# Turning only four state blocks per half and forming the four combinations behind the turn, with the head and the piece differences laid out anew

## The chip, the cores and the metric

The kernel runs on one core of one Trainium2 chip. The metric is the device time of one execution in microseconds (us). TensorE (PE in the profile) does matrix products and transposes, VectorE (DVE), ScalarE (ACT) and GpSimd (POOL) do elementwise work, SyncE (SP) issues the DMAs. SBUF is the on-chip memory, PSUM the memory that TensorE writes, eight banks of 128x512 numbers of 32 bit.

## The reference

A layer norm and a ReLU turn x (2048x256) into a state; five steps of a gated graph network follow on a 0/1 adjacency matrix A (2048x2048); a second, smaller graph layer ends it.

```python
h = relu(layernorm(x)); state = h
for _ in range(5):
    a_in  = A   @ (state @ in_W.T  + in_b)
    a_out = A.T @ (state @ out_W.T + out_b)
    a = concat([a_in, a_out, state])
    r = sigmoid(a @ r_W.T + r_b); z = sigmoid(a @ z_W.T + z_b)
    h_hat = tanh(concat([a_in, a_out, r * state]) @ h_W.T + h_b)
    state = (1 - z) * state + z * h_hat
x = x + tanh(state @ o1_W.T + o1_b) @ o2_W.T + o2_b
```

## The kernel before, in words

The state is kept turned (features on the partitions) in `state_t`, in four chunks of 512 nodes, worked on in the order 2, 0, 3, 1 (line 51). A and its transpose lie in SBUF as fp8 numbers, cut into tiles.

**The products with A** use Winograd's seven-product scheme. The state is cut into blocks L11, L12, L21, L22 (two halves of the nodes by two halves of the features), A into X11 to X22. Four combinations of state blocks (S1 to S4) and four differences of A's pieces (T1 to T4) are needed beside them. `product` (line 1447) multiplies one left piece, split into a high and a low f16 part in `Lp`, by one piece of A. Step 0 does without the scheme: it has 16 plain sums, the groups 0 to 15 (`group0`, line 1392). The T pieces are made meanwhile on VectorE, 64 instructions of 128x1024 fp8 (`build`, line 998), and step 1 is the first to use them.

**A step** (t = 1 to 4) has the products for the first 1024 nodes, chunks 0 and 1, the products for the others, chunks 2 and 3 (lines 1683 to 1714). In a chunk TensorE does six gates of 18 matmuls. For each gate VectorE adds two terms in PSUM (`add_degrees`, lines 1069 and 1070), ScalarE applies the sigmoid or tanh (line 602), and VectorE updates the state (lines 1076 to 1096). All engines go through their instructions in the order written down.

**From one step to the next** the new state has to become left pieces. For each half of the nodes (h = 0 when chunks 2 and 0 are done, h = 1 when all are), the S combinations are formed on `state_t` in the turned form: for h = 0 on GpSimd (`combine_state`, lines 419 to 431), for h = 1 on VectorE (lines 1106 to 1116). Then seven blocks are turned by TensorE, four 128x128 transposes each (`turn_left`, line 1552; TURNS, line 56), 14 blocks in a step; each is split by one ScalarE and one VectorE instruction (lines 615 and 1101). Nine turns stand between the gates of chunks 2 and 3 (TURN_AT, line 62), five between the products of the next step (lines 1687 to 1694). The first of them follow P1, P5 (each the front four tiles) and P2 of the next step.

**The head** (until about 45 us) loads weights, x and A by SP's queue, in this order; the biases come as columns of single numbers, two of them behind the first four tiles of A (lines 362 to 369). x is normalised by VectorE (line 892), ScalarE (line 501, chunk 1) and GpSimd (line 412, chunk 2, four tiles and then a clamp). ScalarE casts A's 16 tiles to fp8 (`cast`), TensorE turns them (`turn_adj`), VectorE takes them out (line 885). `bias_sums` (line 1359) is 48 matmuls of one column.

**Group 0 to 11**: between their matmuls stand turns of A and of x at places written as (group, matmul) in TURN_ADJ_AT and TURN_X_AT. When the last turn of x (turn_x(7)) is taken, VectorE folds A's columns, 16 instructions (line 898); ScalarE sums each (line 522), and copies groups 4 to 7 to SBUF in between (`park_sum`, line 525; groups 6 and 7 wait for the parks of 4 and 5). The largest degree goes through one matmul at (8, 4) (line 1427) and scales everything behind. `split_uv0` (line 1022) splits the 16 sums; chunks 0 and 1 stand between groups 11 and 12, and the first turn of the state waits for all 16 splits (line 1559).

## Time and profile before

| | |
|---|---|
| median of 3 runs | 1140.58 us (1137.49 to 1143.01) |
| profiled execution | 1137.12 us, span of the core 1135.3 us |
| mean granted TensorE clock | 0.983 |
| matmul instructions | 5574 |

The table's last line counts TensorE's instructions; the profile's page gives the busy time of each engine over the whole span, so it is an average over stages. For each stage the timelines show what an engine did and what ended its waits.

### The profile page before, as it was taken

The numbers are of one execution on the slowest core, as the hardware profiler recorded it, in microseconds if no ns is written. First come the engines' busy times: TensorE is split into PE (matmuls) and PEld (weight loads), VectorE is DVE, ScalarE is ACT, GpSimd is POOL, SyncE is SP. The second block draws the span as 40 slices with busy tenths as digits, with TensorE's granted clock in tenths as the row PEclk, the third lists the DMA queues.
The fourth block names the chain that finished last, engine by engine and source line by source line (L and its number), as shares of the span: only waits on it lengthen the run. The fifth ranks groups of instructions, "written<-read, shape, count | busy, mean of one in ns | idle before, by whom it ended". The sixth has DMA issues, their size and how long they took to land.

```text
span 1135.3 us, 13445 instructions
## 1 busy us (share of the span) xinstructions
PE 1093.5 (96%) x5574; PEld 550.0 (48%) x5574; DVE 665.5 (59%) x989; ACT 371.7 (33%) x557; POOL 107.7 (9%) x94
## 2 busy tenths in 40 slices
PE   7899999799899799999999999999999999999897
PEld 6654444354444345454444545444454544444466
DVE  6568867977467715752652575274257426416776
ACT  4856323032223123332222332232233223222354
POOL 1417300200000002000000200000020000003000
PEclk9799999999999899999999999999999999999998
DMA  9740000000000000000000000000000000003002
GB/s 348 267 155 1 1 1 1 1 1 1 1 1 1 1 1 1 1 1 1 1 1 1 1 1 1 1 1 1 1 1 1 1 1 1 1 1 117 0 1 76
DMA packets 11004, 27.99 MB, mean 25 GB/s; under 512 B 2368, under 2 KB 6080, under 8 KB 8896
## 3 DMA queue, kind: packets, MB, share of 16 engines
q1 hardware_dynamic: 10944, 27.14, 6.6%
q8 instruction: 44, 0.72, 0.3%
q14 instruction: 16, 0.13, 0.0%
HBM read 25.04 MB, written 2.10 MB: 24 GB/s over the span
## 4 chain that ended last, share of the span: by engine, by line
PE 73%; DVE 19%; ACT 4%; DMA 1%; SPq 1%; issue 1%; DVEq 0%
PE psum L1487 33%; PE psum L1505 26%; PE psum L1401 7%; DVE psum L1070 3%; DVE psum L1069 3%; ACT psum L602 2%; PE psum L1587 2%; DMA bcol<-L_gnn_out_b_dram 1%; ACT work L602 1%; DVE state_t L1088 1%; DVE psum L1095 1%; DVE state_t L1096 1%; DVE psum L1076 1%; DVE work L1081 1%; ACT work L609 1%; PE psum L1724 1%
## 5 line engine op out<-in xcount | busy, mean ns | idle before, releaser
L1505 PE MATMUL psum<-work,W 128*128 128x512 f16 x2160 | 474.1, 380 | 2.2 <-DVE work L1027 2.2
L1505 PEld LDWEIGHTS psum<-work,W 128*128 128x128 f16 x2160 | 212.1, 98 | 254.6 <-issue 3.3
L1487 PE MATMUL psum<-Xu,Lp 128*128 128x512 fp8e4 x896 | 197.9, 381 | 7.0 <-DVE Xu L1005 7.0
L1487 PE MATMUL psum<-Xv,Lp 128*128 128x512 fp8e4 x896 | 197.3, 379 | 0.0
L1487 PEld LDWEIGHTS psum<-Xu,Lp 128*128 128x128 f16 x896 | 88.1, 98 | 113.4 <-DVE Xu L1005 7.5
L602 ACT ACTIVATE psum<-psum,gate_b,inv 128x512 f32<-128x512 f32 x80 | 60.1, 751 | 243.0 <-DVE psum L1070 243.0
L1487 PEld LDWEIGHTS psum<-Xv,Lp 128*128 128x128 f16 x896 | 87.8, 98 | 103.0
L1069 DVE SCALAR_TENSOR_TENSOR psum<-work,c_gate,psum 128x512 f32<-128x512 f16 x120 | 89.7, 747 | 23.0 <-PE psum L1505 23.0
L435 POOL TENSOR_TENSOR work<-work 128x512 f32<-128x512 f32 x16 | 20.8, 1301 | 768.1 <-ACT work L548 768.1
L1070 DVE SCALAR_TENSOR_TENSOR psum<-work,c_gate,psum 128x512 f32<-128x512 f16 x120 | 90.7, 756 | 4.2
L1042 DVE TENSOR_TENSOR work<-psum,work 128x512 f32<-128x512 f32 x16 | 11.1, 691 | 133.9 <-PE psum L1487 133.9
L1052 DVE SCALAR_TENSOR_TENSOR work<-work,u_scale 128x512 f16<-128x512 f32 x48 | 36.1, 751 | 83.4 <-ACT work L579 83.4
L548 ACT ACTIVATE work<-psum 128x512 f32<-128x512 f32 x64 | 38.1, 595 | 128.0 <-PE psum L1487 128.0
L579 ACT ACTIVATE work<-work,u_scale 128x512 f16<-128x512 f32 x48 | 34.6, 722 | 104.5 <-DVE work L1042 58.4
L602 ACT ACTIVATE work<-psum,gate_b,inv 128x512 f32<-128x512 f32 x40 | 31.1, 777 | 99.6 <-DVE psum L1070 99.6
L1401 PE MATMUL psum<-Xu,Lp 128*128 128x512 fp8e4 x256 | 60.3, 386 | 2.6 <-issue 2.6
L1401 PE MATMUL psum<-Xv,Lp 128*128 128x512 fp8e4 x256 | 56.3, 379 | 0.0
L1088 DVE SCALAR_TENSOR_TENSOR state_t<-work,state_t 128x512 f32<-128x512 f32 x40 | 28.2, 706 | 33.8 <-ACT work L602 33.8
L1081 DVE SCALAR_TENSOR_TENSOR work<-psum,k_scale,work 128x512 f16<-128x512 f32 x40 | 30.0, 750 | 30.2 <-ACT work L609 30.2
L1076 DVE TENSOR_TENSOR psum<-psum,state_t 128x512 f32<-128x512 f32 x40 | 28.0, 699 | 32.8 <-ACT psum L602 32.8
L1095 DVE TENSOR_TENSOR psum<-psum,work 128x512 f32<-128x512 f32 x40 | 28.0, 699 | 32.8 <-ACT psum L602 32.8
L1101 DVE SCALAR_TENSOR_TENSOR Lp<-psum,Lp 128x512 f16<-128x512 f32 x56 | 36.6, 683 | 15.6 <-ACT Lp L615 15.6
(172 smaller groups left out, 922.2 us busy)
## 6 DMA issues: line engine op xcount, KB each, us to landing
work<-adj_dram SPq DMA_DIRECT2D x16, 1024.0 KB, 7.7
Xv<-x_dram SPq DMA_DIRECT2D x8, 256.0 KB, 7.9
Xv<-x_dram SPq DMA_DIRECT2D x4, 512.0 KB, 8.1
out_dram<-Xv SPq DMA_DIRECT2D x8, 256.0 KB, 2.0
...
```

The costliest lines, as they stand in the source:

```text
L548: nc.scalar.activation(scratch[:, slot, :], what, ACT.Copy).then_inc(ready, 1)
L602: nc.scalar.activation(dst, b, ACT.Tanh if q == H else ACT.Sigmoid, bias=gate_b[:, u:u + 1], scale=inv[:, q:q + 1]).then_inc(gate_on, 1)
L1069: link(nc.vector.scalar_tensor_tensor(b, deg[:, 0, cols], c_gate[:, u, 0:1], b, ALU.mult, ALU.add))
L1070: nc.vector.scalar_tensor_tensor(b, deg[:, 1, cols], c_gate[:, u, 1:2], b, ALU.mult, ALU.add).then_inc(gate_biased, 1)
L1076: nc.vector.tensor_tensor(b, b, state_t[:, f, chunk_of(ORDER[K % CHUNKS])], ALU.mult).then_inc(rs_ready, 1)
L1081: nc.vector.scalar_tensor_tensor(s_reset[:, LO, f, :], gate_bank(K % CHUNKS, f), k_scale[:, 0:1], s_reset[:, HI, f, :], ALU.mult, ALU.subt ...
L1088: nc.vector.scalar_tensor_tensor(st, zt[:, f, :], 1.0, st, ALU.subtract, ALU.mult).then_inc(dve_chain, 1)
L1095: link(nc.vector.tensor_tensor(h, h, zt[:, f, :], ALU.mult))
L1101: nc.vector.scalar_tensor_tensor(Lp[:, LO, piece, 4 * h:4 * h + 4, :], bank[TURN_BANKS[i]].rearrange("p (t n) -> p t n", n=P), STATE_SCALE ...
L1401: last = mm(bank[b], Lp[:, part, left, t, :], moving(d, p, 2 * q + j, t), start=(i == 0), stop=(i == 31))
L1487: last = mm(bank[SET_BANKS[d][b]], Lp[:, part, piece, i, :], moving(d, p, right, i), start=(fresh and i == 0 and part == HI), stop=(i == H ...
L1505: last = mm(b, W16[:, wp, q, k, m * P:(m + 1) * P], src, start=(first and i == 0 and j == 0), stop=(final and i == len(kts) - 1 and j == 2))
```

## The change

Only the blocks L11, L12, L22, L21 of each half are turned (BASES, 8 turns a step in place of 14); the combinations are formed on VectorE from the turned blocks in PSUM, four of the blocks (L21 of the first half; L12, L22, L21 of the second) are first copied to SBUF by ScalarE (`copy_base`). No combination is left on GpSimd. Six turns stand in chunks 2 and 3, two behind P2 of the next step. In the head the biases are loaded as rows right behind the weights, turned by one transpose and copied by ScalarE; the normalised x is already scaled by 1024, the clamp moves into the operations that read it, GpSimd normalises two tiles and ScalarE six; the order of casts, parks and turns is laid out anew. The matmul of the largest degree moves from (8, 4) to (7, 4), the last turn of x from (4, 28) to (4, 20), and VectorE does low_combined(2) behind first_state(7) in place of ahead of it. Of the 64 builds 16 move to GpSimd: 12 once 8 splits of step 0 are done, 4 behind the second add_c22 of step 1. VectorE's other 48 are dealt out anew (25 until chunk 0, none in the chunks of step 0, 12 behind chunk 1, 11 in step 1's first products). Cut to its core:

```diff
 G = len(GATES)
 RZ_BANKS = [(6, 7), (4, 5)]
 
-TURNS = [(0, L11), (0, L12), (0, L22), (0, S1), (0, S3), (0, S2), (0, S4),
- (1, L12), (1, L22), (1, L11), (1, S1), (1, S3), (1, S2), (1, S4)]
-TURN_BANKS = [0, 1, 2, 3, 0, 1, 2, 3, 0, 4, 5, 4, 5, 4]
-NT = len(TURNS)
-COMBS = [S1, S3, S2, S4]
-TURN_AT = {(2, 0): (0, 1), (2, 1): (2, 3), (2, 2): (4, 5), (2, 3): (6,), (3, 1): (7, 8)}
+BASES = [(0, L11), (0, L12), (0, L22), (0, L21), (1, L12), (1, L22), (1, L11), (1, L21)]
+BASE_BANKS = [0, 1, 2, 3, 3, 0, 4, 5]
+NB = len(BASES)
+LEFTS = [(0, L11), (0, L12), (0, L22), (0, S1), (0, S2), (0, S3), (0, S4),
+ (1, L12), (1, L22), (1, L11), (1, S1), (1, S2), (1, S3), (1, S4)]
+NT = len(LEFTS)
+COMB_SLOT = {S1: 0, S2: 1, S3: 3, S4: 2}
+COMBS = [S1, S2, S3, S4]
+BASES_AT = {(2, 0): (0, 1), (2, 1): (2, 3), (3, 1): (4, 5)}
+COPIES_AT = {(2, 1): (3,), (3, 1): (4, 5)}
+COMBS_AT = {(2, 1): (S1,), (2, 2): (S2, S3, S4)}
+LEFTS_AT = {(2, 0): (0, 1), (2, 1): (2,), (2, 2): (3, 4), (2, 3): (5,), (3, 0): (6,), (3, 1): (7, 8)}
...
 
 SPLITS0 = [0, 1, 2, 3, 8, 9, 10, 11, 6, 7, 4, 5, 12, 13, 14, 15]
 
-TURN_ADJ_AT = {(0, 8): 4, (0, 22): 5, (1, 4): 6, (1, 14): 7, (1, 26): 8, (2, 8): 9, (2, 22): 10,
-       (3, 2): 11, (3, 14): 12, (3, 26): 13, (4, 8): 14, (4, 20): 15}
-TURN_X_AT = {(1, 20): 0, (2, 14): 1, (2, 28): 2, (3, 8): 3, (3, 20): 4, (4, 2): 5, (4, 14): 6, (4, 28): 7}
-SPREAD_AT = {(9, 0): (0, 1), (9, 16): (2, 3), (10, 0): (4, 5), (10, 16): (6, 7)}
+TURN_ADJ_AT = {(0, 8): 4, (0, 22): 5, (1, 2): 6, (1, 12): 7, (1, 24): 8, (2, 2): 9, (2, 14): 10, (2, 26): 11,
+       (3, 6): 12, (3, 20): 13, (4, 2): 14, (4, 12): 15}
+TURN_X_AT = {(1, 18): 0, (1, 30): 1, (2, 8): 2, (2, 20): 3, (3, 0): 4, (3, 12): 5, (3, 26): 6, (4, 20): 7}
+SPREAD_AT = {(8, 16): (0, 1), (9, 0): (2, 3), (9, 16): (4, 5), (10, 0): (6, 7)}
+DEG_TOP_AT = (7, 4)
 
 COLUMNS = [c * PER_CHUNK + k for c in ORDER for k in range(PER_CHUNK)]
 ROWS = [0, 1, 2, 3, 8, 9, 10, 11, 4, 5, 6, 7, 12, 13, 14, 15]
...
+    for i, src in enumerate((in_b, out_b, r_b, z_b, h_b, o1_b)):
+        sp.dma_start(bias_rows[FT * i:FT * i + FT, :], src.rearrange("(m p) -> m p", p=P)).then_inc(biases_loaded, 16)
...
         if i >= STAGING:
             sp.wait_ge(adj_cast, i - STAGING + 1)
         sp.dma_start(a_in[:, i % STAGING, :], rows[it // 2, it % 2]).then_inc(adj_loaded[i % STAGING], 16)
-        if i == STAGING - 1:
-            for s, b in enumerate((in_b, out_b)):
-                sp.dma_start(bcol[:, s, :], b.rearrange("(k p) -> p k", p=P)).then_inc(bcol_loaded, 16)
-        if i == STAGING + 3:
-            for q, src in enumerate((r_b, z_b, h_b)):
-                sp.dma_start(gate_b[:, 2 * q:2 * q + 2],
-                             src.rearrange("(m p) -> p m", p=P)).then_inc(biases_loaded, 16)
-            sp.dma_start(o1b[:, :], o1_b.rearrange("(m p) -> p m", p=P)).then_inc(biases_loaded, 16)
...
+        nc.gpsimd.tensor_scalar(xs[:, j, :], xs[:, j, :], mv[:, j, 0:1], rstd0[:, j:j + 1],
+                                ALU.subtract, ALU.mult).then_inc(h0_pool, 1)
+    def build(kinds):
...
+        p, d = 1, 1
+        for k in kinds:
...
+                    pool.wait_ge(sum0_done, 16)
+                    ins = nc.gpsimd.tensor_tensor(piece[T1], piece[X12], piece[X11], ALU.subtract, saturate=False)
+                elif k == T3:
+                    ins = nc.gpsimd.tensor_tensor(piece[T3], piece[X22], piece[X12], ALU.subtract, saturate=False)
+                elif k == T2:
...
+                else:
...
+                if k in (T3, T2):
+                    ins.then_inc(pool_chain, 1)
+                elif i == 3:
+                    ins.then_inc(x_built[2 * p + d], 1)
...
-    first_norm(2)
+    first_norm(8)
+    first_norm(9)
     pool.wait_ge(c_ready, 1)
     for i in range(TILES):
...
-    combine_state(0)
+    pool.wait_ge(uv0_split, EARLY)
...
+    build((T3, T2, T4))
...
                 add_c22(set_no(t, p, d))
-        if t < STEPS - 1:
-            combine_state(t)
+            if t == 1 and p == 0:
+                build((T1,))
...
+    def copy_base(t, i):
+        h, piece = BASES[i]
+        act.wait_ge(turned, NB * t + i + 1)
+        if i == 3:
+            if t >= 1:
+                act.wait_ge(c22_added, set_no(t, 1, 1) + 1)
+        else:
+            act.wait_ge(left_split, NT * t + 7)
+        slot = {L21: 3, L22: 0, L12: 2}[piece]
+        nc.scalar.activation(scratch[:, slot, :], bank[BASE_BANKS[i]], ACT.Copy).then_inc(base_copied, 1)
...
+        h, piece = LEFTS[i]
+        if piece in COMBS:
+            act.wait_ge(comb_dve, 8 * t + 4 * h + COMBS.index(piece) + 1)
+        else:
+            act.wait_ge(turned, NB * t + BASES.index((h, piece)) + 1)
+        nc.scalar.activation(Lp[:, HI, piece, 4 * h:4 * h + 4, :], left_source(i), ACT.Copy,
...
+    take_biases()
     park_combined(1)
     cast(0)
-    first_norm(1)
+    cast(1)
+    first_norm(4, 8)
+    first_norm(10, 12)
     first_left(0)
-    park_combined(2)
-    cast(1)
     first_left(2)
     cast(2)
...
+    park_combined(2)
     first_left(1)
     first_left(3)
     cast(4)
...
-        if i in (2, 8, 14):
-            park_sum(4 + (2, 8, 14).index(i))
+        if i == 7:
+            park_sum(4)
+        elif i == 13:
+            park_sum(5)
         sum_column(n)
+    park_sum(6)
...
         split_left(0, i)
     for t in range(1, STEPS):
+        act.wait_ge(left_split, NT * t)
         keep_p1(t, 0, 0)
...
         if t < STEPS - 1:
+            copy_base(t, 7)
...
     BUILD = [(d, p, k, i) for d, p, kinds in
-             ((1, 0, (T3, T2, T4)), (0, 0, PIECES), (1, 0, (T1,)), (1, 1, (T3, T2, T4)),
-              (0, 1, PIECES), (1, 1, (T1,))) for k in kinds for i in range(4)]
+             ((1, 0, (T3, T2, T4)), (0, 0, PIECES), (1, 0, (T1,)), (0, 1, PIECES))
...
-    def combine_state(t):
...
-        nc.vector.tensor_tensor(scratch[:, 0, :], l21, l22, ALU.add).then_inc(comb_dve, 1)
-        nc.vector.tensor_tensor(scratch[:, 1, :], l11, l21, ALU.subtract).then_inc(comb_dve, 1)
...
-        nc.vector.tensor_tensor(scratch[:, 2, :], scratch[:, 0, :], l11, ALU.subtract).then_inc(comb_dve, 1)
-        dve.wait_ge(comb_dve, 4 * t + 3)
...
+    def combine_left(t, h, piece):
+        base = 8 * t + 4 * h
+        block = {k: bank[BASE_BANKS[BASES.index((h, k))]] for k in (L11, L12, L22, L21)}
+        if piece == S1:
+            dve.wait_ge(base_copied, 4 * t + (1 if h == 0 else 4))
+            dve.wait_ge(turned, NB * t + (3 if h == 0 else 8))
...
+                ins = nc.vector.tensor_tensor(scratch[:, 0, :], block[L22], scratch[:, 3, :], ALU.add)
...
+                dve.wait_ge(left_split, NT * t + 7)
+                ins = nc.vector.tensor_tensor(scratch[:, 0, :], block[L21], scratch[:, 0, :], ALU.add)
+        elif piece == S2:
+            dve.wait_ge(comb_dve, base + 1)
+            ins = nc.vector.tensor_tensor(scratch[:, 1, :], scratch[:, 0, :], block[L11], ALU.subtract)
+        elif piece == S3:
+            dve.wait_ge(base_copied, 4 * t + (1 if h == 0 else 4))
+            dve.wait_ge(comb_dve, base + 1)
+            ins = nc.vector.tensor_tensor(scratch[:, 3, :], block[L11], scratch[:, 3, :], ALU.subtract)
+        else:
+            dve.wait_ge(comb_dve, base + 2)
+            if h == 0:
+                ins = nc.vector.tensor_tensor(scratch[:, 2, :], block[L12], scratch[:, 1, :], ALU.subtract)
+            else:
+                dve.wait_ge(base_copied, 4 * t + 3)
+                ins = nc.vector.tensor_tensor(scratch[:, 2, :], scratch[:, 2, :], scratch[:, 1, :], ALU.subtract)
+        ins.then_inc(comb_dve, 1)
+    def finish_left(t):
+        combine_left(t, 1, S1)
+        split_left(t, 9)
+        combine_left(t, 1, S2)
+        split_left(t, 10)
+        combine_left(t, 1, S3)
+        split_left(t, 11)
+        combine_left(t, 1, S4)
+        split_left(t, 12)
+        split_left(t, 13)
...
-                if K < 4:
-                    build(1)
             if t < STEPS - 1:
-                for i in TURN_AT.get((pos, n), ()):
-                    split_left(t, i)
+                here = LEFTS_AT.get((pos, n), ())
+                for i in here:
+                    if LEFTS[i][1] not in COMBS:
+                        split_left(t, i)
+                for k in COMBS_AT.get((pos, n), ()):
+                    combine_left(t, 0, k)
+                for i in here:
+                    if LEFTS[i][1] in COMBS:
+                        split_left(t, i)
         if final:
             split_heads()
...
-    build(3)
+    build(4)
...
-    build(2)
+    build(6)
...
-    build(4)
+    build(5)
...
-    build(3)
+    build(5)
...
-    build(4)
+    build(5)
...
-        build(1)
     for i in range(12, 16):
-        build(4)
+        build(3)
         split_uv0(i)
...
-    combine_state(0)
-    for i in range(9, NT):
-        split_left(0, i)
+    finish_left(0)
...
+    pe.wait_ge(biases_loaded, 16 * 6)
+    nc.tensor.transpose(bank[1][:, 4 * UNITS:4 * UNITS + 6 * FT], bias_rows,
+                        ident[0:6 * FT, 0:6 * FT]).then_inc(biases_turned, 1)
     combine(1)
...
-    turn_own_w(0)
     pe.wait_ge(rwt_ready, 3)
     turn_adj(0)
+    turn_adj(1)
     bias_sums()
+    turn_own_w(0)
+    turn_adj(2)
     turn_own_w(1)
     turn_own_w(2)
-    for i in range(1, 4):
-        turn_adj(i)
+    turn_adj(3)
...
-        turn_left(t - 1, 9)
-        turn_left(t - 1, 10)
+        turn_left(t - 1, 6)
+        turn_left(t - 1, 7)
         product(t, 0, 1, "P1", FRONT)
-        turn_left(t - 1, 11)
         product(t, 0, 1, "P5", FRONT)
-        turn_left(t - 1, 12)
         product(t, 0, 1, "P2", FRONT)
-        turn_left(t - 1, 13)
```

## Rows read from the trace of the kernel before

**Rows 1.** Page part 1: busy time of an engine, its share of the span, instructions.
```profile
PE 1093.5 (96%) x5574; PEld 550.0 (48%) x5574; DVE 665.5 (59%) x989; ACT 371.7 (33%) x557; POOL 107.7 (9%) x94
```

**Rows 2.** Waits of TensorE: us in total, times, longest.
```profile
PE psum L1364 <- DMA bcol<-L_gnn_out_b_dram: 3.4, 1, 3.4
```

**Rows 3.** Timeline of SP's queue: start, us, DMA issued.
```profile
14.54 0.43 SPq L364 DMA_DIRECT2D bcol<-L_gnn_in_b_dram  x1
```

**Rows 4.** Timeline of TensorE, head: start, us, what [idle before <-releaser].
```profile
37.83 1.95 PE L1343 MATMUL psum<-ident,Xu 128*128 128x128 f32 x8
...
39.57 2.26 PE L1387 MATMUL psum<-ident,Xv 128*128 128x128 f16 x24
...
44.44 3.48 PE L1401 MATMUL psum<-Xu,Lp 128*128 128x512 fp8e4 x8 [2.61 <-issue]
```

**Rows 5.** Timeline of ScalarE, head.
```profile
25.33 2.07 ACT L501 ACTIVATE Xv<-Xv,shift,rstd 128x256 f32<-128x256 f32 x4 [2.16 <-DVE shift L918]
...
28.46 1.07 ACT L481 ACTIVATE Lp<-psum 128x512 f32<-128x512 f32 x2
...
35.21 1.06 ACT L512 ACTIVATE Lp<-Xv 128x1024 f16<-128x1024 f32 x1 [3.79 <-POOL Xv L416]
...
36.17 1.89 ACT L466 ACTIVATE Xv<-work 128x2048 fp8e4<-128x2048 int32 x1
```

**Rows 6.** Timeline of TensorE, step 0's groups 4 to 8.
```profile
89.66 21.75 PE L1401 MATMUL psum<-Xu,Lp 128*128 128x512 fp8e4 x100
...
112.11 0.22 PE L1427 MATMUL psum<-Lp,ones 128*128 128x128 f16 x1
```

**Rows 7.** Timeline of VectorE, fold of the columns and what follows.
```profile
90.81 18.23 DVE L898 TENSOR_TENSOR work<-Xu 128x1024 fp8e4<-128x1024 fp8e4 x16
...
111.10 0.28 DVE L980 TENSOR_SCALAR Lp<-ident,dtop 128x128 f16<-128x128 f16 x1
```

**Rows 8.** Timeline of TensorE, end of step 0 and step 1.
```profile
187.28 27.79 PE L1401 MATMUL psum<-Xv,Lp 128*128 128x512 fp8e4 x128
...
218.58 4.45 PE L1505 MATMUL psum<-work,W 128*128 128x512 f16 x12 [2.22 <-DVE work L1027]
...
228.98 1.98 PE L1587 MATMUL psum<-ident,state_t 128*128 128x128 f32 x8 [5.95 <-DVE work L1027]
...
295.63 13.98 PE L1487 MATMUL psum<-Xu,Lp 128*128 128x512 fp8e4 x64
...
389.14 11.21 PE L1487 MATMUL psum<-Xu,Lp 128*128 128x512 fp8e4 x43 [7.02 <-DVE Xu L1005]
```

**Rows 9.** Windows: stretch, its us, busy PE, PEld, DVE, ACT, POOL; granted clock, DMA.
```profile
220.00:222.00 2.00, 2.00 (x7) 0.64 (x5) 2.00 (x3) 0.00 (x0) 0.00 (x0) 0.50 0.00 0
```

**Rows 10.** Timeline of VectorE, between step 0's chunks 1 and 2.
```profile
197.35 2.29 DVE L1016 TENSOR_TENSOR Xu<-Xu 128x1024 fp8e4<-128x1024 fp8e4 x1
```

**Rows 11.** Timeline of GpSimd, the same stretch.
```profile
196.86 1.70 POOL L426 TENSOR_TENSOR work<-state_t 128x512 f32<-128x512 f32 x1 [73.01 <-DVE state_t L1096]
```

**Rows 12.** Groups of GpSimd by form: busy us, mean ns, idle before.
```profile
L435 POOL TENSOR_TENSOR work<-work 128x512 f32<-128x512 f32 x16 | 20.8, 1301 | 768.1 <-ACT work L548 768.1
...
L456 POOL TENSOR_TENSOR Xv<-Xv,Lp 128x256 f32<-128x256 f32 x16 | 12.8, 837 | 18.6 <-DMA Xv<-x_dram 18.6
```

**Rows 13.** Timeline of VectorE, chunks 2 and 3 of step 2.
```profile
636.41 0.76 DVE L1069 SCALAR_TENSOR_TENSOR psum<-work,c_gate,psum 128x512 f32<-128x512 f16 x1 [2.42 <-PE psum L1505]
...
688.54 0.69 DVE L1096 TENSOR_TENSOR state_t<-psum,state_t 128x512 f32<-128x512 f32 x1
...
691.87 1.28 DVE L1101 SCALAR_TENSOR_TENSOR Lp<-psum,Lp 128x512 f16<-128x512 f32 x2
```

**Rows 14.** Timeline of TensorE, the same stretch.
```profile
632.33 4.05 PE L1505 MATMUL psum<-work,W 128*128 128x512 f16 x18
...
636.21 1.11 PE L1587 MATMUL psum<-ident,state_t 128*128 128x128 f32 x8
...
697.62 7.72 PE L1487 MATMUL psum<-Xu,Lp 128*128 128x512 fp8e4 x35
```

More of the change, by code:

```diff
@@ new lines, in build @@
+            def build(kinds):
+                p, d = 1, 1
+                for k in kinds:
+                    for i in range(4):
+                        piece = [x_piece(d, p, j)[:, 2 * i:2 * i + 2, :] for j in range(7)]
+                        if k == T1:
+                            pool.wait_ge(sum0_done, 16)
[3 more added lines that the diff above has]
+                        elif k == T2:
+                            pool.wait_ge(pool_chain, i + 1)
+                            ins = nc.gpsimd.tensor_tensor(piece[T2], piece[T3], piece[X11], ALU.add, saturate=False)
+                        else:
+                            pool.wait_ge(pool_chain, 4 + i + 1)
+                            ins = nc.gpsimd.tensor_tensor(piece[T4], piece[X21], piece[T2], ALU.subtract, saturate=False)
+                        if k in (T3, T2):
+                            ins.then_inc(pool_chain, 1)
+                        elif i == 3:
+                            ins.then_inc(x_built[2 * p + d], 1)
@@ L682, in _ @@
             cast(4)
+            own_weights(0)
             cast(5)
-            own_weights(0)
+            own_weights(1)
             cast(6)
-            own_weights(1)
+            own_weights(2)
             cast(7)
-            own_weights(2)
+            park_sum(0)
             cast(8)
-            park_sum(0)
             cast(9)
@@ L697, in _ @@
             cast(12)
+            park_sum(2)
             cast(13)
-            park_sum(2)
             cast(14)
@@ L704, in _ @@
             for i, n in enumerate(COLUMNS):
-                if i in (2, 8, 14):
-                    park_sum(4 + (2, 8, 14).index(i))
+                if i == 7:
+                    park_sum(4)
+                elif i == 13:
+                    park_sum(5)
                 sum_column(n)
+            park_sum(6)
+            act.wait_ge(u_scale_ready, 1)
+            for i in range(4):
+                split_uv0(i)
             park_sum(7)
-            act.wait_ge(u_scale_ready, 1)
-            for i in range(5):
-                split_uv0(i)
-            for i in range(4):
+            deg_taken(0)
+            deg_taken(1)
+            split_uv0(4)
+            for i in range(2, 6):
                 deg_taken(i)
             split_uv0(5)
-            deg_taken(4)
-            deg_taken(5)
-            act.wait_ge(scales_ready, 1)
-            act.wait_ge(biases_loaded, 16 * 4)
-            split_state(0)
             deg_taken(6)
             deg_taken(7)
+            act.wait_ge(scales_ready, 1)
+            split_state(0)
             split_uv0(6)
@@ L726, in _ @@
             chunk(1)
-            for g in range(8, 16):
-                split_uv0(g)
+            for i in range(8, 16):
+                split_uv0(i)
             chunk(2)
             chunk(3)
+            copy_base(0, 7)
             for i in range(9, NT):
@@ L931, in _ @@
             take_adj(0)
+            first_low(0)
+            take_adj(1)
             first_low(2)
[L933 removed]
             take_adj(2)
@@ L992, in _ @@
             BUILD = [(d, p, k, i) for d, p, kinds in
-                     ((1, 0, (T3, T2, T4)), (0, 0, PIECES), (1, 0, (T1,)), (1, 1, (T3, T2, T4)),
-                      (0, 1, PIECES), (1, 1, (T1,))) for k in kinds for i in range(4)]
+                     ((1, 0, (T3, T2, T4)), (0, 0, PIECES), (1, 0, (T1,)), (0, 1, PIECES))
+                     for k in kinds for i in range(4)]
             built = [0]
@@ L1238, in _ @@
                 if t < STEPS - 1:
-                    combine_state(t)
-                    for i in range(9, NT):
-                        split_left(t, i)
+                    finish_left(t)
             def first_layer(c):
@@ L1552, in turn_left @@
             def turn_left(t, i):
-                h, piece = TURNS[i]
-                b = bank[TURN_BANKS[i]]
+                h, piece = BASES[i]
+                b = bank[BASE_BANKS[i]]
                 if i < 4:
```

189 lines of the change are left out of this document (89 added, 100 removed).

## The prediction

> **What bounds the kernel.** The page's busy shares come first: TensorE is busy 96% of the span [rows 1], so the rest, some 40 us, is all that better hiding can give; beyond that only work taken from TensorE helps. The chain of waits has TensorE in nearly every piece from step 1 on, but VectorE in the head and in step 0. The list of TensorE's waits then gives the places, the bias DMA among them [rows 2], and the timelines their sizes. Four things are to be seen there. Ahead of group 0, at 44.44, TensorE waits 2.61 us, and ScalarE has itself stood 3.79 us for GpSimd's share of x [rows 4, 5]. Behind step 0's sums it waits 2.22 and 5.95 us for VectorE's splits, which stand among builds [rows 8]. In step 1 it waits 7.02 us for a build [rows 8]. In a later step TensorE doesn't stop at all, but VectorE ends chunk 3 only at 689.23, just ahead of the turns that need it [rows 13, 14].
>
> **The head.** ScalarE starts on the norms at 25.33. Anew it does six tiles there (6 x 0.52 = 3.1), two left pieces (2.1), casts 2 and 3 (3.8) and a park (1.07), with no wait for GpSimd, whose two tiles are done sooner: 35.4 [rows 5]. cast(1) moves into the 2.16 us that ScalarE waits ahead of 25.33. TensorE then turns two gates' weights (1.95) and tile 3 (a third of 2.26), at the slow pace of these rows (0.24 us a transpose of weights, where a block of four takes 0.55 in [rows 14]): 38.1 [rows 4]. VectorE must still take that tile out, one where it now has several in the 2.61 us, so I take half: 39.4 in place of 44.44, **5.0 us gained**. The bias wait of 3.4 us [rows 2] lies inside this and is not counted again. Six bias DMAs now stand ahead of x on SP's queue, 0.43 us each [rows 3], 2.6 us; I cost them at nothing, since x's statistics stand behind the weights' maxima on VectorE, and at 2.6 us if that cover is gone.
>
> **The largest degree.** From the end of turn_x(7) (89.66) to the scaled diagonal (111.38) pass 21.7 us, nearly all of it the fold (18.23) [rows 6, 7]. TensorE needs 104 matmuls of 0.216 us from (4, 28) to (8, 4), 22.4 us, so it comes 0.7 us late and doesn't wait. Anew it has 80 matmuls from (4, 20) to (7, 4), 17.3 us. The way through VectorE gets longer, as low_combined(2) (two splits, some 1.28 us as in [rows 13]) now stands between: 22.8 us. **TensorE waits 5.5 us**, a part at (6, 0), where park_sum(4) now stands behind seven column sums. This gives the head's gain back: +0.5 us in all. The clock can add more: behind 2.22 us of waiting 12 matmuls took 4.45 us where 2.6 is usual, 1.9 lost, and the granted clock stood at 0.50 there, the 1.2 GHz level [rows 8, 9]. Two of these are the upper end.
>
> **Builds on GpSimd.** None of its rows is fp8 of 128x1024. Its additions of 128x256 and 128x512 take 0.84 and 1.30 us [rows 12], so 1024 columns give about 2.2 by the slope; 1.3 is the floor, 2.6 (two of 512) the upper end. I take 2.2: 12 builds are 26 us, in chunk 0. They collide with VectorE: a build, 1.14 us as the fold's instructions of the same form [rows 7], took 2.29 while GpSimd added [rows 10, 11]. In chunk 0 four VectorE instructions have two SBUF inputs (keep_part, split_state). I give three half a build and the last, right behind another, a whole one: 2.5 x 2.2 = 5.5 us, against two builds that leave chunk 0 (2.3). The Trainium skill's GPSIMD Engine Reference, section "Elementwise — side-by-side cycle accounting", has an addition of 2048 fp32 at 4497 ns against 2293 on VectorE; by that ratio a build would be 2.2 us, an estimate, and the sum the same. Chunk 1 loses its two builds and is hardly touched. VectorE, which is through chunk 1 and the first split behind it at 197.35 [rows 10], is there at 198.2 (four builds fewer, -4.6, and +5.5). Then 7 splits (0.64) and 12 builds (1.14), 18.2 us, end at 216.4.
>
> **Step 0's second half.** TensorE ends group 15 at 215.1 [rows 8], with the head 215.6, and comes to the first turn 3.9 us later; the splits are done by then. So the waits of 8.2 us and the slow matmuls behind them go. What comes next is VectorE in chunks 2 and 3.
>
> **Four turned blocks.** In a step six of 14 turns go, about 0.5 us each (1.11 for two [rows 14]), 2.8 us of TensorE. But VectorE has no time to spare there: from 636.41 to 689.23 it waits only for ScalarE [rows 13]. It gets four combinations for h = 0 that GpSimd had (4 x 0.64, priced as the split beside them), and waits at two places for split halves behind ScalarE's copies, 0.5 each (1.07 for two [rows 5]): one copy in chunk 2, two in chunk 3, about 1.2 in all. So it ends 3.8 us later, at 693.0. TensorE is at the turn of L21 after 248 matmuls and 7 turns, at 689.3, and waits until 693.0. With that turn and the 24 matmuls behind it (5.2), P1's back half starts at 698.7 where it now starts at 697.62 [rows 14]: **+1.1 us a step**, the turns' gain and more gone. The second half's combinations and splits (9 x 0.64 and a copy, until 700) end ahead of the products that wait for each. With a slow stretch as in [rows 8, 9] behind the wait it is +3.0; I take +2.0.
>
> **Sum.** From chunk 2's start to P1's back half a step then has 65.3 + 2.0 = 67.3 us. Step 0: 215.6 + 67.3 = 282.9 against 295.63: -12.7. Step 1: the wait of 7.02 goes, as that set's differences are ready long before, and the slow matmuls behind it (43 in 11.21, usual 9.3): -8.9 [rows 8]. GpSimd's four late builds fall into these products; VectorE waits there for TensorE, so nothing is added, 2 to 4 us if that cover is gone. Three more steps: +6.0. Total -15.6: the execution of 1137.12 us becomes 1121.5. The median shown is 3.5 us above that execution, so the forecast is 1125.
>
> **Rivals.**
> (a) *The turns' gain is kept*: if VectorE's four combinations hide, each of four steps gains 2.8 instead of losing 2.0: 1125 - 19 = 1106. For it: TensorE is the bound everywhere by the page. Against it: the timeline of VectorE, without a wait on TensorE.
> (b) *GpSimd holds VectorE up in chunks 0 and 1.* With 2.6 us a build and both chunks hit, VectorE comes 2.5 x 2.6 = 6.5 us later in each, 205.8 + 18.2 = 224 where 219.5 is wanted; with slow matmuls behind that, and gates held up on the way, 8 to 10 us are given back: 1134. The Trainium skill's SBUF — State Buffer, section "Who interferes with whom", says that the two engines' shared ports are an exclusive lock for a whole instruction, which [rows 10, 11] agree with.
> (c) *Slower*: the same lock, with much longer builds. At p us a build VectorE has the splits for the first turn at 192.8 + 5p + 18.2; from p = 6 on that costs TensorE 21 us, more than all that was gained, and at 7 us the time is 1151. For it: no row has fp8 on GpSimd. Against it: its additions take 0.8 to 1.3 [rows 12].
> (d) *Nothing moves*: the head's wait and slow matmuls behind every new wait eat it, with a slow head (group 0 not before 43) on top: 1137.
>
> **Chances.** Forecast 0.6, (a) 0.1, (b) 0.17, (c) 0.08, (d) 0.05. The forecast's own range is 1116 to 1133 (slow stretches or none in the steps: -4 to +4; the head up to +4; the SP issues 2.6). To leave no more than 2 in 10 out, the range takes in (b) and (d): 1110 to 1139. A change of under 0.5%, 5.7 us, can't be told from none here. Faster by more: the forecast, (a), and the better half of (b), 0.79; within: 0.13; slower: 0.08.
>
> **What would show it.** Right: TensorE's waits lose the 7.0 and 5.9 us; new ones stand at (6, 0) and (7, 4), some 5 us together, and before the turn of L21, some 3 us in each of four steps; group 0 starts near 39; GpSimd's builds take about 2.2 us; P1's back half of step 1 starts near 282. Wrong: TensorE without a wait behind chunk 3 (then (a)), builds over 3 us or VectorE past 220 at the last split ((b), (c)), group 0 not before 43.

## The result and the profile after

The changed kernel takes **1124.2 us** (median of 4 runs, 1120.6 to 1125.0) where the kernel before, run beside it, takes 1140.2: a ratio of 0.9853, interval 0.9821 to 0.9886. The profiled execution took 1120.55 us (span 1118.8), 16.6 less than the 1137.12 it is set against. Where they come from is best seen at the same place of each step, the 64 matmuls of P1's back half and what follows:

| TensorE starts (us) | before | after | difference | by the prediction's terms |
|---|---|---|---|---|
| group 0 | 44.44 | 40.09 | -4.4 | -5.0 |
| chunk 0's first gate | 140.66 | 139.10 | -1.6 | +0.5 |
| chunk 2's first gate | 214.90 | 216.52 | +1.6 | +0.5 |
| P1's back half, step 1 | 295.63 | 282.76 | -12.9 | -12.7 |
| the same, step 2 | 501.10 | 482.68 | -18.4 | -19.6 |
| the same, step 3 | 697.62 | 680.15 | -17.5 | -17.6 |
| the same, step 4 | 894.15 | 877.62 | -16.5 | -15.6 |
| whole execution | 1137.12 | 1120.55 | -16.6 | -15.6 |

The page of the changed kernel, busy time by engine and the head of the chain that ended last; it answers to [rows 1]:
```profile
PE 1078.6 (96%) x5479; PEld 535.3 (48%) x5479; DVE 661.8 (59%) x988; ACT 382.1 (34%) x576; POOL 116.7 (10%) x91
...
PE 66%; DVE 21%; ACT 8%; issue 2%; SPq 1%; DMA 1%; POOL 0%; DVEq 0%; ACTq 0%
```
TensorE has 15 us less work, and VectorE has a fifth of the chain. Where TensorE waits for it, the list of waits says (engine, line, waited for: us in total, times, longest).
```profile
PE psum L1600 <- DVE work L1115: 9.2, 5, 3.0
PE psum L1672 <- DVE state_t L1152: 7.2, 4, 1.8
```
The timeline of TensorE puts them in order (start, us, what, [idle before and its releaser]). The 7.02, 5.95 and 2.22 us of [rows 8] are gone, and the 3.4 us for the biases [rows 2]. Two more waits of the kernel before went with them that the prediction doesn't name, one in group 1 and one ahead of the first combination turned for the second half of step 0's state:
```profile
60.12 0.63 PE L1376 MATMUL psum<-ident,Xv 128*128 128x128 f32 x4 [0.82 <-DVE W L861]
...
288.13 0.75 PE L1587 MATMUL psum<-ident,work 128*128 128x128 f32 x4 [3.03 <-DVE work L1111]
```
In their place stand, in the changed kernel: 2.22 and 1.33 us at (6, 0) and (7, 4); 3.01 at chunk 1; 2.27 in step 1; and in each of four steps 1.54 ahead of chunk 3's gates and 1.8 ahead of L21's turn.
```profile
26.02 8.75 PE L1450 MATMUL psum<-biases,work 128*128 128x1 f32 x48
...
40.09 1.89 PE L1496 MATMUL psum<-Xu,Lp 128*128 128x512 fp8e4 x8 [1.44 <-issue]
...
92.77 9.53 PE L1496 MATMUL psum<-Xu,Lp 128*128 128x512 fp8e4 x36 [2.22 <-ACT Xu L552]
103.64 0.23 PE L1522 MATMUL psum<-Lp,ones 128*128 128x128 f16 x1 [1.33 <-DVE Lp L1030]
...
165.59 4.69 PE L1600 MATMUL psum<-work,W 128*128 128x512 f16 x21 [3.01 <-DVE work L1115]
...
243.42 7.93 PE L1600 MATMUL psum<-work,W 128*128 128x512 f16 x36 [1.54 <-DVE work L1115]
...
277.00 0.74 PE L1672 MATMUL psum<-ident,state_t 128*128 128x128 f32 x4 [1.80 <-DVE state_t L1152]
...
325.35 4.92 PE L1600 MATMUL psum<-work,W 128*128 128x512 f16 x22 [2.27 <-DVE work L1091]
```
VectorE's timeline shows the cause at chunk 1: two keep_part (L1144) and split_state (L1115), whose inputs all lie in SBUF, beside one that reads PSUM (L1125).
```profile
154.60 1.64 DVE L1144 SCALAR_TENSOR_TENSOR state_t<-work,state_t 128x512 f32<-128x512 f32 x1 [0.84 <-ACT work L626]
156.16 0.74 DVE L1125 SCALAR_TENSOR_TENSOR psum<-work,c_gate,psum 128x512 f32<-128x512 f16 x1
158.54 2.08 DVE L1144 SCALAR_TENSOR_TENSOR state_t<-work,state_t 128x512 f32<-128x512 f32 x1 [0.84 <-ACT work L626]
160.54 4.90 DVE L1115 SCALAR_TENSOR_TENSOR work<-state_t,k_scale,work 128x512 f16<-128x512 f32 x2
```
And GpSimd's timeline what ran beside them, the 12 differences in chunk 0 and the four late ones in step 1:
```profile
141.90 7.90 POOL L439 TENSOR_TENSOR Xv<-Xv 128x1024 fp8e4<-128x1024 fp8e4 x4 [24.15 <-DVE work L1083]
149.76 8.34 POOL L442 TENSOR_TENSOR Xv<-Xv 128x1024 fp8e4<-128x1024 fp8e4 x4
158.07 9.23 POOL L445 TENSOR_TENSOR Xv<-Xv 128x1024 fp8e4<-128x1024 fp8e4 x4
...
316.25 10.30 POOL L437 TENSOR_TENSOR Xv<-Xv 128x1024 fp8e4<-128x1024 fp8e4 x4
```
A keep_part is 0.69 us elsewhere and two split_state 1.41; here they took 1.64, 2.08 and 4.90, 5.8 us more together, while L1125 stayed at 0.74. In step 1 the four late differences took GpSimd 2.58 us each, against 1.98 for the first four in chunk 0.

### The profile page after: what moved, and what is told of

The parts are those of the page before. It is cut to its first block, busy times and chain, and to the rows that moved or that the text cites. A ratio compares the mean times of both kernels' runs of the same rounds, so it can differ in the third digit from the quotient of the medians.

```text
span 1118.8 us, 13273 instructions
## 1 busy us (share of the span) xinstructions
PE 1078.6 (96%) x5479; PEld 535.3 (48%) x5479; DVE 661.8 (59%) x988; ACT 382.1 (34%) x576; POOL 116.7 (10%) x91
## 4 chain that ended last, share of the span: by engine, by line
PE 66%; DVE 21%; ACT 8%; issue 2%; SPq 1%; DMA 1%; POOL 0%; DVEq 0%; ACTq 0%
PE psum L1582 32%; PE psum L1600 21%; PE psum L1496 8%; DVE psum L1126 4%; DVE psum L1125 4%; ACT psum L626 3%; DVE Lp L1157 2%; DVE work L1115 2%; ACT work L626 2%; DVE state_t L1144 1%; DVE psum L1132 1%; ACT work L546 1%; DVE psum L1151 1%; DVE state_t L1152 1%; DMA work<-adj_dram 1%
## 5 line engine op out<-in xcount | busy, mean ns | idle before, releaser
L626 ACT ACTIVATE psum<-psum,biases,inv 128x512 f32<-128x512 f32 x80 | 60.0, 750 | 232.7 <-DVE psum L1126 232.7
L1582 PEld LDWEIGHTS psum<-Xv,Lp 128*128 128x128 f16 x896 | 87.7, 98 | 104.8
L1125 DVE SCALAR_TENSOR_TENSOR psum<-work,c_gate,psum 128x512 f32<-128x512 f16 x120 | 89.8, 748 | 23.1 <-PE psum L1600 23.1
L603 ACT ACTIVATE work<-work,u_scale 128x512 f16<-128x512 f32 x48 | 34.6, 722 | 109.1 <-DVE work L1098 58.4
L626 ACT ACTIVATE work<-psum,biases,inv 128x512 f32<-128x512 f32 x40 | 31.1, 777 | 99.9 <-DVE psum L1126 99.9
L1144 DVE SCALAR_TENSOR_TENSOR state_t<-work,state_t 128x512 f32<-128x512 f32 x40 | 30.7, 768 | 33.8 <-ACT work L626 33.8
L1496 PEld LDWEIGHTS psum<-Xv,Lp 128*128 128x128 f16 x256 | 25.1, 98 | 30.2
```

Of the source, the lines that this page charges most:

```text
L603: nc.scalar.activation(uv[:, 4 * q + 2 * d + f, HI, :], src, ACT.Copy, scale=u_scale[:, 0:1]).then_inc(uv_hi[c], 1)
L626: nc.scalar.activation(dst, b, ACT.Tanh if q == H else ACT.Sigmoid, bias=gate_b[:, u:u + 1], scale=inv[:, q:q + 1]).then_inc(gate_on, 1)
L1125: link(nc.vector.scalar_tensor_tensor(b, deg[:, 0, cols], c_gate[:, u, 0:1], b, ALU.mult, ALU.add))
L1144: nc.vector.scalar_tensor_tensor(st, zt[:, f, :], 1.0, st, ALU.subtract, ALU.mult).then_inc(dve_chain, 1)
L1496: last = mm(bank[b], Lp[:, part, left, t, :], moving(d, p, 2 * q + j, t), start=(i == 0), stop=(i == 31))
L1582: last = mm(bank[SET_BANKS[d][b]], Lp[:, part, piece, i, :], moving(d, p, right, i), start=(fresh and i == 0 and part == HI), stop=(i == H ...
```

## The experiments

All times are medians of at least four executions. The kernel before ran beside each on the same chip (medians of 1138.2 to 1140.2 us), so it is the ratios that compare one row with another.

| kernel | us | ratio to before | interval |
|---|---|---|---|
| the change | 1124.2 | 0.9853 | 0.9821 to 0.9886 |
| head_alone | 1138.6 | 0.9992 | 0.9976 to 1.0009 |
| old_turning | 1118.5 | 0.9817 | 0.9789 to 0.9845 |
| builds_dve | 1125.5 | 0.9883 | 0.9855 to 0.9911 |
| t1_dve | 1121.4 | 0.9844 | 0.9825 to 0.9863 |
| builds_in_gaps | 1118.5 | 0.9819 | 0.9799 to 0.9838 |
| pool_late | 1132.9 | 0.9943 | 0.9920 to 0.9967 |
| head_early_parks | 1125.5 | 0.9882 | 0.9855 to 0.9910 |
| builds_head | 1113.4 | 0.9773 | 0.9750 to 0.9797 |
| gaps_filled | 1108.5 | 0.9733 | 0.9711 to 0.9754 |
| old_turning_builds_head | 1107.4 | 0.9710 | 0.9684 to 0.9735 |
| all_three | 1096.5 | 0.9620 | 0.9605 to 0.9636 |

**Which part made the gain.** Two kernels take the change apart. In head_alone only the head of the change is laid over the kernel before:
```diff
-                if i == STAGING - 1:
-                    for s, b in enumerate((in_b, out_b)):
...
+            for i, src in enumerate((in_b, out_b, r_b, z_b, h_b, o1_b)):
...
-            first_norm(1)
+            first_norm(4, 8)
+            first_norm(10, 12)
...
+DEG_TOP_AT = (7, 4)
```


> The kernel before with the changed kernel's head (biases, norms, order of the first sums) and nothing else: all 14 blocks turned, the differences where they were. Theory (the head's 4.4 us are given back at the largest degree and by VectorE's builds behind step 0's sums, which don't start sooner; the gain came from the differences): the time of before, 1139 us (1136 to 1141). Rival (the head's gain is kept where no four-block turning and no GpSimd builds stand): 1135.

Measured 0.9992: nothing. Its TensorE starts group 0 at 39.81, loses 2.22 and 1.24 us at the two places of the change, and waits 2.25 and 7.63 us for VectorE behind step 0's sums, where [rows 8] have 2.22 and 5.95: what the head won and had left is waited away there.
```profile
216.78 2.76 PE L1518 MATMUL psum<-work,W 128*128 128x512 f16 x12 [2.25 <-DVE work L1031]
...
227.18 1.98 PE L1600 MATMUL psum<-ident,state_t 128*128 128x128 f32 x8 [7.63 <-DVE work L1031]
```

In old_turning head and differences are the change's, and the turning is that of before:
```diff
-BASES_AT = {(2, 0): (0, 1), (2, 1): (2, 3), (3, 1): (4, 5)}
+TURN_AT = {(2, 0): (0, 1), (2, 1): (2, 3), (2, 2): (4, 5), (2, 3): (6,), (3, 1): (7, 8)}
...
-            finish_left(0)
+            combine_state(0)
+            for i in range(9, NT):
+                split_left(0, i)
```


> The head and the differences as in the changed kernel, the turning of all 14 blocks and GpSimd's combinations for h = 0 as before. Theory (turning four blocks alone costs some 1.0 us in each of four steps, since VectorE's four combinations more make TensorE wait 3.3 us where the turns saved 2.8; all that was gained came from the head and from the differences): without it 1124.2 - 4 = 1120 us (1117 to 1123), no TensorE wait behind chunk 3 or ahead of chunk 3's gates in steps 1 to 3. Rival (a part of the 16 us came from the turns): this kernel is slower than the changed one, 1128 to 1135.

Measured 0.9817. The waits behind step 0's sums and the 7.02 us are gone here too, and only the change's waits at (6, 0), (7, 4), chunk 1 and in step 1 are left. By the ratios the turning of four blocks costs the change 0.0036 of 1140 us, 4 us, but the two intervals overlap. The traces are sharper: from P1's back half of step 2 to that of step 3 it takes 196.52 us in the kernel before (501.10 to 697.62) and in old_turning (483.84 to 680.36), 197.47 in the change (482.68 to 680.15). That is 0.95 us a step, 3.8 if it is the same in all four. The differences with the head bring 0.0175, 20 us (0.9992 less 0.9817; the head alone brings none of it; the differences without the head weren't run). The rival falls: no part of the gain came from the turns.

**GpSimd's differences.** The first trial gives all 16 of the last set to VectorE:
```diff
-            build((T3, T2, T4))
...
-                    if t == 1 and p == 0:
-                        build((T1,))
...
-                     ((1, 0, (T3, T2, T4)), (0, 0, PIECES), (1, 0, (T1,)), (0, 1, PIECES))
+                     ((1, 0, (T3, T2, T4)), (0, 0, PIECES), (1, 0, (T1,)), (0, 1, PIECES), (1, 1, PIECES))
```


> The changed kernel, but the 16 differences of the last set (d = 1, p = 1) are formed by VectorE in step 1, behind chunk 5, and GpSimd forms none. Theory (GpSimd's builds lock VectorE out, which makes TensorE wait 3.0 us at chunk 1's first gate and 2.3 us in step 1): both waits go, VectorE's keep_part and split_state in chunk 0 are back at 0.69 and 1.41 us, 16 x 1.14 = 18.2 us of builds fit into the 19 us in which VectorE waits for that set's products; 1124.2 - 5.3 = 1119 us (1117 to 1122). Rival 1 (VectorE is late at chunk 1 for its own work, not for GpSimd): the 3.0 us stay, 1122. Rival 2 (the builds come out as a new wait in step 1, for the sums of set 2): 1124 or more.

Both waits went, and rival 2 came true as well. TensorE and VectorE of this kernel in step 1:
```profile
361.34 20.88 PE L1579 MATMUL psum<-Xu,Lp 128*128 128x512 fp8e4 x96
386.42 6.13 PE L1579 MATMUL psum<-Xu,Lp 128*128 128x512 fp8e4 x16 [4.19 <-ACT work L569]
```
```profile
366.19 4.62 DVE L1060 TENSOR_TENSOR Xv<-Xv 128x1024 fp8e4<-128x1024 fp8e4 x4
...
379.81 4.62 DVE L1052 TENSOR_TENSOR Xv<-Xv 128x1024 fp8e4<-128x1024 fp8e4 x4
384.35 0.68 DVE L1095 TENSOR_TENSOR work<-psum,work 128x512 f32<-128x512 f32 x1
```
VectorE is through chunk 5 only at 366.2, 5 us behind TensorE, and then forms differences until 384.3; the sum of set 2 (L1095) that was due at 375 comes 9 us late, TensorE waits 4.19, and its next 16 matmuls take 6.13 us where 3.6 is usual. I had counted VectorE's 19 us from TensorE's start of the set. builds_in_gaps puts the same 16 elsewhere:
```diff
+BUILD_AT = {(4, 0, 0), (4, 0, 1), (4, 1, 0), (4, 1, 1), (5, 2, 0), (5, 3, 0), (5, 4, 0), (5, 5, 0)}
...
                     add_degrees(K, n)
+                    build((K, n, 0) in BUILD_AT)
                     if n < 2:
                         reset_state(K, n)
+                        build((K, n, 1) in BUILD_AT)
                         split_rs(K, n)
...
-                between(len(BUILD))
+                between(4)
                 for d in range(2):
                     add_c12(t, 1, d)
                     split_uv(t, 1, d, C12)
+                    between(2)
                     split_uv(t, 1, d, C22)
+                    between(2)
```


> The changed kernel without GpSimd's differences, as builds_dve, but VectorE's 16 builds stand in step 1 where it has time: 8 in its 0.8 us waits for ScalarE in chunks 4 and 5, 4 behind chunk 5, 4 between the splits of set 2. Theory (builds_dve lost at 386.42 what it had gained at chunk 1, since 16 builds in a row, from 366 to 384 us, made the sums of set 2 late): chunk 1's wait of 3.0 and step 1's of 2.3 us are gone and none comes in their place: 1124.2 - 5.3 = 1119 us (1117 to 1122). Rival (VectorE has no 18 us to spare in step 1 in any order): 1124.

Measured 1118.5: chunk 1's wait and step 1's are gone and none stands in their place. GpSimd forms no difference here, and the gain is no smaller than the change's. So what the new layout of the differences brings comes from where they stand in VectorE's program, no longer in front of step 0's splits and of a product of step 1, and not from GpSimd's doing a quarter of them. t1_dve takes the four late differences alone off GpSimd:
```diff
-                    if t == 1 and p == 0:
-                        build((T1,))
...
-                     ((1, 0, (T3, T2, T4)), (0, 0, PIECES), (1, 0, (T1,)), (0, 1, PIECES))
+                     ((1, 0, (T3, T2, T4)), (0, 0, PIECES), (1, 0, (T1,)), (0, 1, PIECES), (1, 1, (T1,)))
```


> The changed kernel with the four late differences (T1 of the last set) on VectorE behind chunk 5; GpSimd keeps the 12 of step 0. Theory (GpSimd's four, at 316 to 326 us, are what makes VectorE late for chunk 4's first gates): the 2.27 us wait in step 1 goes, chunk 1's 3.0 us stay: 1122 us (1120 to 1124). Rival (VectorE's own builds between the sums make it late): 1124, the wait stays.

The trace says yes: the 2.27 us are gone, the 3.03 at chunk 1 stay. The time alone can't tell 2 us here (0.9844, its interval holds 0.9853). Last, the collision made larger:
```diff
             pool.wait_ge(x_turned, 2 * CHUNKS)
+            pool.wait_ge(gate_summed, 2 * G)
             build((T3, T2, T4))
```


> The changed kernel, in which GpSimd starts its 12 differences only behind chunk 1, where VectorE forms 12 of its own. Theory (an instruction of VectorE with two inputs in SBUF waits out a whole one of GpSimd): chunk 1's wait of 3.0 us goes, but VectorE's builds take some 3 us each while GpSimd's last, its last split comes at about 236 us where it came at 218, TensorE waits there some 18 us: 1139 us (1133 to 1145). Rival (the two share the memory, each is slowed by a part): VectorE some 5 us later, 1122 to 1126.

Measured 1132.9, 0.1 us outside my range, and far from the rival. VectorE's timeline of this kernel (four splits with both inputs in SBUF, then differences, between them splits of PSUM), and GpSimd's beside it:
```profile
193.92 9.13 DVE L1084 SCALAR_TENSOR_TENSOR work<-Xu,u_scale,work 128x512 f16<-128x512 f32 x4
202.97 8.91 DVE L1056 TENSOR_TENSOR Xu<-Xu 128x1024 fp8e4<-128x1024 fp8e4 x3
211.81 0.74 DVE L1084 SCALAR_TENSOR_TENSOR work<-psum,u_scale,work 128x512 f16<-128x512 f32 x1
212.47 8.25 DVE L1056 TENSOR_TENSOR Xv<-Xv 128x1024 fp8e4<-128x1024 fp8e4 x3
...
222.43 2.35 DVE L1064 TENSOR_TENSOR Xu<-Xu 128x1024 fp8e4<-128x1024 fp8e4 x2
...
228.77 0.74 DVE L1084 SCALAR_TENSOR_TENSOR work<-psum,u_scale,work 128x512 f16<-128x512 f32 x1
```
```profile
207.82 11.81 POOL L445 TENSOR_TENSOR Xv<-Xv 128x1024 fp8e4<-128x1024 fp8e4 x4
```
A split takes 2.28 us (0.68 at the same place of the change, 2.73 for four), a difference 2.97 and 2.75 (1.17 as soon as GpSimd is through), and GpSimd's own go from 1.98 to 2.95. One of each alone is 1.17 + 1.98 = 3.15 us, so each takes nearly the time of both: the two take turns. Whether they do so by whole instructions, as the theory has it, these rows don't show. A split from PSUM stays at 0.74 (at 211.81, beside GpSimd). I was too high: GpSimd's 12 met four splits and six differences, some 17 us of waiting, but VectorE came to them 2.5 us earlier than in the change (193.92 against 196.42) and lost a wait of 2.7 us for ScalarE, so the last split ends at 229.5, 11.3 later than in the change and not 18. TensorE waits 3.35 and 5.36 us for it.

**The head.**
```diff
-DEG_TOP_AT = (7, 4)
+DEG_TOP_AT = (8, 4)
...
-                if i == 7:
+                if i == 5:
                     park_sum(4)
-                elif i == 13:
+                elif i == 10:
                     park_sum(5)
```


> The changed kernel with the parking of sums 4 and 5 between the column sums moved ahead by two and three places, and the matmul that spreads the largest degree moved from (7, 4) to (8, 4), behind which VectorE has four builds anyway. Theory (these two waits are 2.2 + 1.3 us of TensorE with 1.8 us of slow matmuls between them, but VectorE is busy without a gap from 83 to 142 us, and only 1.4 us of it idle ahead of chunk 0's first gate): both waits go, TensorE comes to chunk 0 some 5 us earlier, and 1.3 us arrive at the end: 1123 us (1121 to 1124). Rival (TensorE is the bound here): all 5.3 us arrive, 1119.

The rival falls, and even my 1.3 us didn't arrive (0.9882). The waits at (6, 0) and (7, 4) are gone, but:
```profile
162.19 25.57 PE L1600 MATMUL psum<-work,W 128*128 128x512 f16 x108 [5.02 <-DVE work L1115]
...
275.73 0.75 PE L1672 MATMUL psum<-ident,state_t 128*128 128x128 f32 x4 [1.81 <-DVE state_t L1152]
```
chunk 1's wait grew from 3.01 to 5.02, and the 108 matmuls behind it took 25.57 us instead of 23.47. From group 0 to L21's turn it takes 236.8 us, in the changed kernel 236.9. With builds_in_gaps the same edit must pay:

> builds_in_gaps and head_early_parks together. Theory (the head's 5 us came to nothing alone because VectorE, held up by GpSimd, was 5.0 us late at chunk 1): without GpSimd's builds TensorE comes to chunk 1's gates at about 157 us where it came at 165.6, without a wait: 1119 - 4 = 1115 us (1112 to 1118). Rival (VectorE is late for its own 25 builds ahead of chunk 0): 1119, the head's gain is a wait in chunk 0 or behind it.

Measured 1113.4, 5 us better than builds_in_gaps, and no wait of over 0.7 us from group 0 to chunk 3's gates. What the head wins is lost or kept by what VectorE does 60 us later.

**VectorE's gaps.** In the changed kernel VectorE waits for ScalarE behind each add_degrees and reset_state (chunk 2, step 1):
```profile
432.20 0.75 DVE L1125 SCALAR_TENSOR_TENSOR psum<-work,c_gate,psum 128x512 f32<-128x512 f16 x1
432.98 0.76 DVE L1126 SCALAR_TENSOR_TENSOR psum<-work,c_gate,psum 128x512 f32<-128x512 f16 x1
434.58 0.69 DVE L1144 SCALAR_TENSOR_TENSOR state_t<-work,state_t 128x512 f32<-128x512 f32 x1 [0.85 <-ACT work L626]
435.19 0.68 DVE L1178 TENSOR_TENSOR work<-work,psum 128x512 f32<-128x512 f32 x1
435.79 0.68 DVE L1183 TENSOR_TENSOR work<-psum,work 128x512 f32<-128x512 f32 x1
```
and does combinations (here L1178, L1183) and then splits right behind, where they hold up everything after. gaps_filled moves them into the wait:
```diff
+FILL_AT = {(2, 1, 0): (0,), (2, 1, 1): (1,), (2, 2, 0): (2, "S1"), (2, 2, 2): ("S2",), (2, 3, 0): ("S3",),
+           (2, 4, 0): (3,), (2, 5, 0): (4,), (3, 0, 0): ("S4",), (3, 0, 1): (5,), (3, 1, 0): (6,),
+           (3, 2, 0): (7,), (3, 3, 0): (8,)}
...
                     add_degrees(K, n)
+                    fill(t, pos, n, 0)
                     if n < 2:
                         reset_state(K, n)
+                        fill(t, pos, n, 1)
                         split_rs(K, n)
...
-                        here = LEFTS_AT.get((pos, n), ())
...
+                    fill(t, pos, n, 2)
```


> The changed kernel, VectorE's program in chunks 2 and 3 reordered alone: splits and combinations of h = 0 stand where it waits 0.8 us for ScalarE (behind add_degrees and reset_state), not behind the gate's last instruction. No instruction is added or taken out. Theory (VectorE ends chunk 3 late because it stands still some 16 times 0.8 us for ScalarE in these two chunks and does the new work beside those gaps): the waits of 1.55 us ahead of chunk 3 and 1.8 us ahead of L21's turn go in each of four steps, 13 us: 1111 us (1109 to 1114). Rival 1 (the gaps are taken up in another way, or ScalarE's halves come late): half of it, 1117 to 1119. Rival 2 (VectorE's work as such is too much there): 1124.

Measured 1108.5, 0.0120 below the change, 13.7 us. VectorE and TensorE of this kernel in the same chunks:
```profile
430.87 0.76 DVE L1129 SCALAR_TENSOR_TENSOR psum<-work,c_gate,psum 128x512 f32<-128x512 f16 x1
431.53 0.68 DVE L1160 SCALAR_TENSOR_TENSOR Lp<-psum,Lp 128x512 f16<-128x512 f32 x1
432.13 0.68 DVE L1175 TENSOR_TENSOR work<-psum,work 128x512 f32<-128x512 f32 x1
432.73 0.68 DVE L1147 SCALAR_TENSOR_TENSOR state_t<-work,state_t 128x512 f32<-128x512 f32 x1
...
469.34 0.69 DVE L1155 TENSOR_TENSOR state_t<-psum,state_t 128x512 f32<-128x512 f32 x1
```
```profile
425.99 23.47 PE L1605 MATMUL psum<-work,W 128*128 128x512 f16 x108
449.30 1.11 PE L1677 MATMUL psum<-ident,state_t 128*128 128x128 f32 x8
...
472.69 1.11 PE L1677 MATMUL psum<-ident,state_t 128*128 128x128 f32 x8
```
keep_part (L1147) now follows without a wait; the last state_t (L1155) is there at 470.03, 2.7 us ahead of the turns that start at 472.69; the eight transposes of L22 and L21 run in one piece, and the 1.54 and 1.8 us are gone. From P1's back half of step 2 to that of step 3 it takes 193.71 us (478.82 to 672.53), 2.8 less than before, which is what the prediction gave for six turns. The same instructions, in another order, turn the loss of 4 us into a gain.

**Together.** all_three is the three edits above and nothing more, gaps_filled, builds_in_gaps and head_early_parks.

> gaps_filled, builds_in_gaps and head_early_parks together. If the three act in different places, their gains add: 1108.5 - 5.3 - 4 = 1099 us (1096 to 1103). Rival (the gaps of VectorE in step 0 are needed by more than one of them): 1104 to 1108.

Measured **1096.5 us, ratio 0.9620**: the gains add (0.0120 by gaps_filled and 0.0080 by builds_head, 0.0233 together). TensorE has no wait of over 0.7 us from group 0 to the end of step 4's products, and is busy 98% of the span. And all_three with 14 turned blocks:

> all_three with the turning of 14 blocks and GpSimd's combinations, so without the four turned blocks. Theory (once VectorE's new work stands in its gaps, the six turns fewer are worth 2.8 us in each of four steps, where in the changed kernel they cost 1.0): 1096.5 + 11 = 1107.5 us (1105 to 1111). Rival (the reordering alone made the gain, the turns are worth nothing): 1097.

Measured 1107.4. So four turned blocks are worth 0.0090, 10 us, once VectorE's side is hidden. Where it isn't they cost 4 us (the change against old_turning) to 7 us (builds_head, 0.9773, against this kernel, 0.9710, whose intervals don't overlap; two of builds_head's four steps have a slow stretch of 1.7 us behind the wait).

## Why the prediction was right

The time (1125 against 1124.2) and the main sum held: the waits of 7.0, 5.95 and 2.2 us behind step 0's sums and in step 1 went, and by old_turning the head and the differences bring 20 us; the turning's own gain was more than eaten. That the total is so close is in part luck, since single terms were off by up to 3 us and cancel. Term by term:

- **The head**: group 0 came 4.4 us sooner, 5.0 said. ScalarE's walk held (the park that the own weights wait for is done at 35.09, 35.4 said, without a wait for GpSimd), and TensorE was as late by itself: the 48 one-column matmuls of the bias sums take 8.75 us, nearly all of it at a granted clock of 0.50. The DMAs for the biases cost nothing, as said: VectorE's statistics of x start at 14.32 us, before at 14.49. "This gives the head's gain back" held in part: by chunk 0 2.8 of the 4.4 us were given back, not 5.5, and head_alone shows where the rest went, behind step 0's sums. The reason stands in [rows 4]: before, the first eight matmuls of group 0 took 3.48 us, now 1.89. That slow stretch, and the wait of 0.82 us at 60.12, went with the change, 2.5 us together, and I had not counted them.
- **The largest degree**: 5.5 us said, at (6, 0) and (7, 4) (my own terms, 21.7 + 1.28 less 17.3, give 5.7). It was 2.22 and 1.33 and between them 1.8 us of slow matmuls, 5.4 in all: the slow stretch lies inside the 5.5, not on top. builds_in_gaps has no slow stretch there (36 matmuls in 7.94 us) and waits 2.93 at (7, 4) instead of 1.33.
- **Builds on GpSimd**: 2.2 us each said; 1.98, 2.09 and 2.31 measured for the three groups of four in chunk 0, the longer ones where VectorE was held up too, and 2.58 for the four late ones. The Trainium skill's GPSIMD Engine Reference, section "Elementwise — side-by-side cycle accounting", gave 2.2 by its fp32 ratio, an estimate; the first four fp8 rows here are a tenth below it. The collision was 5.8 us where I had 5.5. **The failed step** is where it lands: "Chunk 1 loses its two builds and is hardly touched". I looked for the delay at the splits behind step 0's sums, 50 us on, and not at the next thing TensorE asks of VectorE, the split of chunk 1's own state (split_state) ahead of chunk 1's gates: 3.01 us, which went when GpSimd's builds did (builds_dve, builds_in_gaps). The Trainium skill's SBUF — State Buffer, section "Who interferes with whom", says that a VectorE instruction with two SBUF inputs contends with GpSimd's reads and that one with at most one, outside the two-port modes, doesn't; the rows agree (4.90 for two split_state, 0.74 for L1125), and so does pool_late.
- **The late builds in step 1**: "nothing is added, 2 to 4 us if that cover is gone". It was gone: 2.27. I took GpSimd's start to be where VectorE waits; it began at 316.25, where VectorE had a split and two differences due (1.72 and 5.97 us, usually 0.75 and 2.35). t1_dve, without these four, doesn't wait there.
- **Four turned blocks**: 3.7 us of waiting said, 1.54 + 1.80 = 3.3 measured; I saw one place, there are two, since split_state stands behind the same combinations. VectorE's waits for ScalarE's copies were 0.22 and 0.71 us in a step, 0.9 where I had 1.2 (three copies at 0.5 would be 1.5). I took +2.0 a step, between +1.1 and, with a slow stretch, +3.0; it was +0.95 in steps 2 and 3 (197.47 against 196.5). That is the mis-sized term: no slow stretch followed these waits in this execution, whose 24 matmuls behind L21's turn take 5.34 us each time.
- **The sum**: errors of opposite sign, some -1.0 in each of steps 1 to 3 and +2.3 in step 1, leave the total within 1 us; so do -2.1 at chunk 0 (the 2.5 us of the first point), +3.0 at chunk 1 and -1.0 from chunk 2 on in the sum for step 0. This is the luck.

Rival (a) fell for the reason given, VectorE's timeline. But the same timeline held its remedy: I counted the waits for ScalarE as time that VectorE doesn't have, and gaps_filled shows that they were time to be had.
